# Sources fetched first, type keys on ScalarE, digits one batch later, short last keys: a graph kernel on one core

## What was changed

The sources and types are fetched ahead of the destinations. The type keys are made by three ScalarE operations (clipping by two Relu passes, then the exponent) in place of two on VectorE. GpSimd is released one step earlier, and VectorE waits for the types only ahead of its first batch. The work between tiles (splitting x, taking digits) comes behind the first batch of a tile and not ahead of it. The extra bit of the last two tiles is set for the columns of each tile's window and not for all.

```diff
@@ consts
+            g.memset(topmost[:, :], float(NTYPE - 1))
@@ -334,8 +336,8 @@
         def _(sp):
             sp.dma_start(last_i[:, 0:FULL], dst_c[P - 1:P, :].partition_broadcast(SUBS)).then_inc(sem("ends_in"), 16)
             sp.wait_ge(sem("pads_set"), 1)
-            for name, ti, m, t in (("dst_in", raw_dst, dst_c, dst_t), ("src_in", raw_src, src_c, src_t),
-                                   ("typ_in", raw_typ, typ_c, typ_t)):
+            for name, ti, m, t in (("src_in", raw_src, src_c, src_t), ("typ_in", raw_typ, typ_c, typ_t),
+                                   ("dst_in", raw_dst, dst_c, dst_t)):
                 sp.dma_start(ti[:, 0:FULL], m).then_inc(sem(name), 16)
                 sp.dma_start(ti[0:TAIL, FULL:FULL + 1], t).then_inc(sem(name), 16)
             for to, of in weights:
@@ -620,16 +623,15 @@
             v.tensor_scalar(one_key[:, :, 1:3, :], src_4[:, :].unsqueeze(2).unsqueeze(3).to_broadcast([P, CP, 2, 2]), LOW - 1, KEY_EXP, ALU.bitwise_and, ALU.bitwise_or)
             v.tensor_scalar(src_w[:, :], src_4[:, :], 0x1F00, KEY_EXP, ALU.bitwise_and, ALU.bitwise_or)
             for n, bits in enumerate((0x1000, 0, 0x40, 0x80, 0xC0)):
-                v.tensor_scalar(is_high[:, n, :], src_high[:, :], float(bits), None, ALU.is_equal)
-            dve.wait_ge(sem("typ_in"), 32)
-            then(v.tensor_scalar(typ_key[:, :], raw_typ[:, :], 0.0, float(NTYPE - 1), ALU.max, ALU.min))
-            v.tensor_scalar(one_key[:, :, 0, :], typ_key[:, :].unsqueeze(2).to_broadcast(twice), KEY_EXP, None, ALU.bitwise_or).then_inc(sem("keys_set"), 1)
+                ins = v.tensor_scalar(is_high[:, n, :], src_high[:, :], float(bits), None, ALU.is_equal)
+            ins.then_inc(sem("keys_set"), 1)
             dve.wait_ge(sem("dst_turned"), 1)
             then(v.tensor_tensor(dst_key[:, :, :], dst_4[:, :].unsqueeze(2).to_broadcast(twice), src_half[:, :].unsqueeze(2).to_broadcast(twice), ALU.add))
 
-            def last_keys():
-
-                then(v.scalar_tensor_tensor(out=dst_key[:, :, :], in0=src_w[:, :].unsqueeze(2).to_broadcast(twice), scalar=LAST_BIT, in1=dst_key[:, :, :],
+            def last_keys(c, n):
+
+                keys = dst_key[:, ds(c, n), :]
+                then(v.scalar_tensor_tensor(out=keys, in0=src_w[:, ds(c, n)].unsqueeze(2).to_broadcast([P, n, 2]), scalar=LAST_BIT, in1=keys,
                                             op0=ALU.bitwise_and, op1=ALU.bitwise_or))
 
             def bias_sums():
@@ -667,6 +669,8 @@
                                 high[:, k % HIGH_RING, 0:m, :, :].unsqueeze(3).to_broadcast(shape),
                                 S[:, k % RING, 0:m, SPAN + TYPES:ROW].rearrange("p u (a b) -> p u a b", b=2).unsqueeze(2).to_broadcast(shape),
                                 ALU.mult).then_inc(sem("S_set"), 1)
+
+            dve.wait_ge(sem("types_turned"), 3)
 
             def one_batch(s, i, c):
 
@@ -717,13 +721,11 @@
             following = 0
             for s in range(SUBS):
                 c = following
-                if s == MAIN_SUBS:
+                if s >= MAIN_SUBS:
                     dve.wait_ge(sem("S_set"), FIRST[s])
-                    last_keys()
-                if s < SUBS - 1:
-                    between(s)
+                    last_keys(c, WINDOWS[s])
                 for i in range(COUNTS[s]):
-                    if s == SUBS - 1 and i == COUNTS[s] // 2:
+                    if i == (COUNTS[s] // 2 if s == SUBS - 1 else 1):
                         between(s)
                     one_batch(s, i, c)
                     if i == 0 and s + 1 < SUBS:
@@ -1391,6 +1393,13 @@
             a.activation(src_4[:, :], raw_src[:, :], ACT.Copy, scale=-1.0, bias=float(N - 1 + SRC_SHIFT)).then_inc(sem("src_turned"), 1)
             act.wait_ge(sem("dst_in"), 32)
             a.activation(dst_4[:, :], raw_dst[:, :], ACT.Copy, scale=-1.0, bias=float(N - 1 + DST_SHIFT)).then_inc(sem("dst_turned"), 1)
+            act.wait_ge(sem("typ_in"), 32)
+            act.wait_ge(sem("consts"), 1)
+            a.activation(typ_over[:, :], raw_typ[:, :], ACT.Relu, scale=-1.0, bias=topmost[:, :]).then_inc(sem("types_turned"), 1)
+            act.wait_ge(sem("types_turned"), 1)
+            a.activation(typ_key[:, :], typ_over[:, :], ACT.Relu, scale=-1.0, bias=topmost[:, :]).then_inc(sem("types_turned"), 1)
+            act.wait_ge(sem("types_turned"), 2)
+            a.activation(one_key[:, :, 0, :], typ_key[:, :].unsqueeze(2).to_broadcast([P, CP, 2]), ACT.Copy, bias=float(KEY_EXP)).then_inc(sem("types_turned"), 1)
             for c in range(NC + 1):
                 rows, k = (P, 4) if c < NC else (LAST, 1)
                 act.wait_ge(sem(f"x_in{c}"), 16)
```

More of the change, by code:

```diff
@@ L145, in graph_kernel @@
     typ_key = place(r, "typ_key", [P, CP], u16)
+    typ_over = place(r, "typ_over", [P, CP], i32)
     thr = place(r, "thr", [SUBS, 1], fp32)
@@ L209, in graph_kernel @@
     eps = sb("eps", [P, 1], fp32)
+    topmost = sb("topmost", [P, 1], fp32)
     assert top[0] <= nc.sbuf_usable_end, (top[0], nc.sbuf_usable_end)
```

## The program it belongs to

```python
# layer 0: messages, summed by destination, into a GRU cell
src_h = h[src] @ W_msg.T + b_msg
msg = src_h + edge_embed[jnp.clip(edge_type, 0, 8)]
messages = jax.ops.segment_sum(msg, dst, num_segments=3125)
x = _layernorm(x + _gru_cell(messages, x, W_ih, W_hh, b_ih, b_hh))
# layer 1: two layers that take the mean over neighbours
def _sage_layer(h, src, dst, w_self, w_neigh, b):
    summed = jax.ops.segment_sum(h[src], dst, num_segments=n_nodes)
    deg = jax.ops.segment_sum(jnp.ones_like(dst), dst, num_segments=n_nodes)
    return h @ w_self + (summed / jnp.maximum(deg, 1.0)[:, None]) @ w_neigh + b
h = jax.nn.relu(_sage_layer(x, src, dst, w_self1, w_neigh1, b1))
x = _layernorm(x + _sage_layer(h, src, dst, w_self2, w_neigh2, b2))
```

## Where the time went without the edit

| what | us |
|---|---|
| time, median of 3 runs (lowest to highest) | 615.02 (611.42 to 620.35) |
| time of the profiled execution | 610.29 |
| its span | 608.4 |
| busy: PE, VectorE (DVE), ScalarE (ACT), GpSimd (POOL) | 516.0, 354.3, 197.1, 161.2 |
| VectorE busy in 20:30, 40:60, 60:100, 100:150, 200:250 | 10.00, 18.20, 38.62, 50.00, 48.75 |
| ScalarE busy in 60:100 | 27.87 |
| TensorE busy in 60:100, 100:150, 200:250 | 30.93, 39.60, 42.27 |
| destination keys on VectorE (L628) start, duration | 13.19, 1.78 |
| first one-hots of a batch (L652) start | 15.00 |
| one store of digits on ScalarE (L1388), median | 2.764 |

### One profiled run, no edit

How to read it: one execution, slowest core, us unless ns; L and a number is a source line. 1 busy time by engine, 2 the same in 40 slices (tenths; PEclk the granted TensorE clock), 3 DMA queues, 4 the chain that set the end, 5 groups by cost and what they waited for, 6 DMA issues and landing times.

```text
span 608.4 us, 9797 instructions
## 1 busy us (share of the span) xinstructions
PE 516.0 (85%) x3066; PEld 288.4 (47%) x3066; DVE 354.3 (58%) x832; ACT 197.1 (32%) x414; POOL 161.2 (26%) x246
## 2 busy tenths in 40 slices
PE   0377778777878887989978999999999999999994
PEld 0244444444444444644443453445545565666662
DVE  5998999999999999922356762101000011333445
ACT  4266776665443302323155461122011130000000
POOL 5643564444474564100011322011001030000000
PEclk9999999999999998999999999999999999999998
DMA  6000000000000000030011101011011022111100
GB/s 200 1 0 2 1 1 2 2 2 1 2 1 2 2 0 1 2 97 6 17 36 36 52 20 38 17 53 52 23 30 52 0 73 75 53 53 53 52 22 20
DMA packets 29476, 17.48 MB, mean 29 GB/s; under 512 B 1846, under 2 KB 28228, under 8 KB 29430
## 3 DMA queue, kind: packets, MB, share of 16 engines
q1 hardware_dynamic: 29430, 16.90, 9.4%
HBM read 10.45 MB, written 6.44 MB: 28 GB/s over the span
## 4 chain that ended last, share of the span: by engine, by line
PE 50%; DVE 27%; issue 12%; POOL 4%; DVEq 3%; ACT 3%; POOLq 0%; DMA 0%; SPq 0%; ACTq 0%
PE PS L1326 13%; PE PS L1053 11%; DVE D L659 7%; DVE S L666 5%; DVE S L652 4%; PE PS L1237 4%; DVE digits L646 3%; POOL high L501 3%; PE PS L1290 2%; PE PS L1114 2%; PE PS L962 2%; PE PS L1151 2%; PE PS L929 2%; PE PS L1225 2%; PE PS L1226 1%
## 5 line engine op out<-in xcount | busy, mean ns | idle before, releaser
L962 PE MATMUL PS<-S,D 128*128 128x169 bf16 x912 | 100.3, 255 | 66.6 <-DVE S L666 64.6
L962 PEld LDWEIGHTS PS<-S,D 128*128 128x128 bf16 x912 | 71.1, 104 | 125.3 <-DVE S L666 60.6
L501 POOL TENSOR_TENSOR high<-is_high,src_w 128x60 bf16 (+4 forms) x137 | 100.8, 739 | 93.5 <-DVE S L666 88.1
L666 DVE TENSOR_TENSOR S<-high,S 128x960 bf16<-128x960 bf16 (+3 forms) x137 | 104.8, 765 | 0.6 <-POOL high L501 0.6
L929 PE MATMUL PS<-AT,xp 128*128 128x512 bf16 x375 | 100.7, 383 | 0.0
L1326 PE MATMUL PS<-xp,AT 128*128 128x384 bf16 (+1 forms) x525 | 85.6, 326 | 0.0
L659 DVE TENSOR_TENSOR D<-row_key,dst_key 128x768 bf16<-128x768 bf16 (+3 forms) x137 | 83.4, 609 | 0.2 <-issue 0.2
L1053 PE MATMUL PS<-AT,x1p 128*128 (+2 forms) x375 | 68.8, 342 | 1.2 <-DVE slot L852 1.2
L1388 ACT ACTIVATE AT<-digits 128x3072 bf16<-128x3072 uint8 (+1 forms) x25 | 67.8, 2713 | 2.5 <-DVE digits L646 1.9
L1326 PEld LDWEIGHTS PS<-xp,AT 128*128 (+2 forms) x525 | 51.5, 98 | 33.9 <-issue 0.3
L1053 PEld LDWEIGHTS PS<-AT,x1p 128*128 128x128 bf16 x375 | 31.7, 98 | 36.0 <-issue 2.0
(11 more groups left out here) (168 smaller groups left out, 589.6 us busy)
## 6 DMA issues: line engine op xcount, KB each, us to landing
slot<-x_rows SPq DMA_DIRECT2D x12, 256.0 KB, 2.9
xstage<-x SPq DMA_DIRECT2D x6, 256.0 KB, 4.8
x_rows<-slot SPq DMA_DIRECT2D x6, 256.0 KB, 2.2
y_rows<-slot SPq DMA_DIRECT2D x6, 256.0 KB, 2.2
res_rows<-slot SPq DMA_DIRECT2D x6, 256.0 KB, 2.2
slot<-res_rows SPq DMA_DIRECT2D x6, 256.0 KB, 2.7
out_rows<-slot SPq DMA_DIRECT2D x6, 256.0 KB, 2.2
slot<-xT SPq DMA_DIRECT2D x3, 256.0 KB, 2.7
```

The source lines that it names most:

```text
L501: g.tensor_tensor(high[:, k % HIGH_RING, 0:m, :, :], is_high[:, :, ds(c, m)].rearrange("p a c -> p c a").unsqueeze(3).to_broadcast(shape), ...
L666: v.tensor_tensor(S[:, k % RING, 0:m, 0:SPAN].rearrange("p u (g a b) -> p u g a b", g=HIGHS, b=2), high[:, k % HIGH_RING, 0:m, :, :].unsqu ...
L962: ins = mm(PS[:, count_bank(s), 0:WIDE], D[:, k % RING, u, :], S[:, k % RING, u, 0:WIDE], start=i == 0 and u == 0, stop=i == COUNTS[s] - 1 ...
```

## Forecast, written ahead of the run

VectorE was taken to set the pace up to about 257 us, with TensorE waiting on its one-hot batches. Savings of 2.7 + 3.0 + 1.4 = 7.1 us take 615.0 to 608 us, with 602 to 613 holding it 8 times in 10.

## Timing with the edit

Change in run time: -0.84%.

The changed kernel takes 608.65 us (median of 20 runs, 604.19 to 613.51) against 614.74 us (20 runs, 608.83 to 620.41). Over the runs within 1.5% of each kernel's fastest the ratio is 0.9916 with a 95% interval of 0.9887 to 0.9945, which is 3.4 to 6.9 us less. From run to run the time and the clock that TensorE is granted both vary, and the profiled run of the changed kernel (613.51 us, clock 0.968) is its slowest, so its stages are compared, and not its span.

What follows compares the result with a forecast made beforehand.

Steps and rivals of the forecast that it cites:

- the earlier start: Before the first batch at 15.00 us: sources fetched first and type operations off VectorE save 2.7 us.
- the digits: Between tiles, 30 to 100 us: one batch in front covers VectorE's waits for transposed words, 3.0 us; extractions stay.
- the last keys: Last tiles: one operation of 1.79 us over all columns becomes two short ones, 1.4 us less.
- The waits for transposed words: VectorE's waits before taking digits, 1.9 us in 30 to 60 and 1.1 us in 60 to 100, would be covered.
- the earlier sources: At the start: with sources fetched first, the key chain should start about 1.4 us earlier.
- the type operations: At the start: two operations of 0.56 and 0.97 us leave VectorE for ScalarE, 1.5 us more saved.
- the key chain: Key work at the start, after ScalarE turns the sources; should start about 1.4 us earlier with the sources first.
- the two short operations: Last keys: they replace one operation of 1.79 us and take an estimated 0.4 us with their drains.
- The feared way to slower: 22 units: later digit stores delay ScalarE's packed copies and TensorE, 0.6 us each, 13 us; about 624 us.

Runs made afterwards that it cites:

- a run with the old order of the digits: Only the short last keys, put into the kernel before; 612.63 us in its one run.
- the second pair: The kernel before and the changed one, both unchanged, each profiled a second time; 614.07 us and 609.65 us.

## Afterwards

### Why the prediction was right, and where its terms were mis-sized

**What the time came to.** 608 us was forecast, with 602 to 613, and inside 2%; 608.65 us was measured. The three terms of the sum were 2.7 us for the earlier start, 3.0 for the digits and 1.4 for the last keys, 7.1 in all. Counting ends 7.12 us earlier in one pair of profiles (250.12 for 257.24 us) and 6.91 us in a second (250.53 for 257.44). That the sum is met so closely is partly luck: each part run alone gave 2.0 us for the start, 4.3 for the digits and 1.5 for the keys, and together they give 0.7 less than these add to.

**Main cause.** VectorE sets the pace of the counting, and before every second tile from the fifth on it took digits from words that ScalarE had, seven times ahead of 100 us, not yet copied. With the digits one batch later those words are there when VectorE comes to them. That part of the change alone brings the end of counting from 257.24 to 252.92 us, 4.32 us and the largest share (0.15 us of it stood at the first batch, which this part does not touch). The earlier start alone brings 1.99 us (255.25). The short last keys bring 1.51 us by the batches around them, with the 122nd batch 0.95 us earlier and the end 2.46. The three add to 7.8 us, 0.7 more than they bring together; digits alone and short keys alone each cut the waits for TensorE behind 200 us from 1.0 to 0.3 us, and together they can do so once.

**Digits, forecast 3.0 us: the right wait, but too small a term.** The waits for transposed words, 1.9 us in 30 to 60 and 1.1 us in 60 to 100, went to nothing, as expected. The forecast missed that VectorE also waited for TensorE in the old order: 0.7 us once near 65 us, which was gone with the digits moved alone, and 1.0 us in two waits between 200 and 260, which fell to 0.3. These 1.4 us and the 3.0 make 4.4, beside the 4.3 measured. The wait near 65 us goes with TensorE's rate at that moment, since a run with the old order of the digits, but with its matmuls at 100 and not 168 ns each there, did not have it. In the run with the digits moved alone the matmuls took 102 ns by then, so whether the new order or the rate took this wait away is not shown.

**The start, forecast 2.7 us: too large.** It was taken as 1.4 us from the earlier sources plus 1.5 us from the type operations, less a little. The operations did leave VectorE, and the types on ScalarE ended 1.3 us before they were needed. The step that failed is that the key chain would start as much earlier as the sources land. The sources were turned 2.11 us earlier, but VectorE's first operation on them then ran beside GpSimd's 2.71 us clearing and took 2.15 us where it had taken 0.37, so that the large operation behind the two short ones began at 8.04 for 8.36 us, only 0.32 earlier. The first batch came 1.81 us earlier: 0.32 us from the sources, where 1.4 had been counted, and 1.49 from the type operations. With the clearing put ahead (3.31 to 6.02 us) the held operation took 0.87 us, but the next one 2.63 for 1.79, with the rest of GpSimd's starting work now beside it. The Trainium skill, "SBUF — State Buffer", section "Who interferes with whom", says that GpSimd and a VectorE instruction in a two-port mode exclude each other for the whole instruction and do not share. The trace agrees: the held operation ended at 7.66 us, 0.21 us behind the end of the clearing.

**Last keys, forecast 1.4 us: the number came out, by luck.** The lead grew from 5.63 to 7.12 us over the last tiles, 1.49 us, and by 1.51 with the short keys alone. But the two short operations were to take 0.4 us in all with their drains, and took 1.07 (0.30 and 0.44 us, behind waits of 0.17 and 0.16), so they save only 0.7 of the 1.79 us. With the short keys alone they took 0.93 us, and a wait of VectorE for TensorE of 0.78 us, which the forecast had not counted, was gone beside them. Moving the digits alone takes this wait away too and adds 0.49 us over the same batches (3.83 to 4.32), so in the whole change the keys stand for about 1.0 of the 1.49 us.

**The feared way to slower did not show.** It was that ScalarE's stores of digits would begin later, hold up the packed copies behind them and through these TensorE, for some 624 us. ScalarE does now wait for the digits, 28.4 us in 23 waits where it was 1.9 in 2, and its stores begin later. But the packed copies and TensorE had room for it: VectorE's waits for TensorE between 30 and 100 us were nil in one profile of the changed kernel and 0.4 us in the other.

**What stays open.** The timed gain is 5.2 us by the ratio (3.4 to 6.9) and 6.1 between the medians, below the 7 us that the counting gave in both pairs. In the second pair 2.5 of 6.9 us were lost behind the counting, in layers that the change does not touch: 60 to 70 us behind the end of counting the granted clock was 0.68 in the changed kernel and 1.00 in the kernel before. The first profile of the changed kernel has 0.68 there too, but the changed kernel with the clearing put ahead has 1.00. The mean granted clock was 0.977 in 25 timed runs of the kernel before and 0.980 in 20 of the changed one, so no run shows that the change itself brings more of such stretches, and whether it does was not settled.

### What to carry to other kernels

Where the engine that sets the pace takes a product of a long chain (here matmul, transpose, copy), put independent work of its own in front of the taking: this moves the wait to an engine with slack at no cost in operations. An input that lands earlier is worth only what the other engines let through at that moment (here 0.32 of 2.11 us), so look at what they run in the new place of the operation, not in the old one. To judge a change of about 1% in a kernel whose total varies with the clock, pair the starts of the same batches in two traces; parts that cannot be told from nothing in the total (a ratio of 0.9982 with an interval across 1) are read there to better than a microsecond, as two traces of the same kernel differ by 0.2 and 0.4 us at the end of counting and by at most 0.8 on the way.

### What the runs showed of the hardware that was not expected

- A GpSimd clearing held a VectorE operation of 0.37 us for 1.8 us more. In all four traces in which the two overlap, the operation ended 0.21 to 0.22 us behind the clearing. The other way round, a clearing of one element on 64 partitions, 0.09 us in the changed kernel, took 1.62 us beside a VectorE operation of 2.63 us.
- The row of the granted clock can be 1.00 while matmuls run at the lower rate. In the kernel before, the 169-column matmuls took 168 to 174 ns each up to 62 us and 100 ns from 66 us on, with a granted clock of 1.00 in both stretches; in the changed kernel 172 to 174 ns went with a granted clock of 0.50 (1.2 GHz), between 45 and 55 us. The time of one matmul told the state better than that row.
- The total goes with the clock, but not closely. The kernel before took 609.87 to 610.73 us (mean 610.22) in its seven runs at a clock of 0.994 and 614.55 to 615.80 us in its five at 0.969, but also 608.85 and 609.21 us in its two at 0.980 and 613.90 in its one at 0.985. The changed kernel took 605.39 and 605.54 us in its two at 0.994, some 4.8 us less than the kernel before at the same clock.
